# Moving the softmax division from the residual phases into the attention phases, and the next batch's query and key loads from SP to ACT

## The chip, the cores and the metric

The kernel runs on one core of a Trainium2 chip. The metric is the device time of one launch in microseconds (us).

## The reference

The input is x of shape 16 x 1024 x 256 (batch, tokens, features), 16 heads of 16 features. Layer normalisation has no scale and no shift. The result is four residual steps in a row:

```
x = x + causal_attention(layernorm(x), W_qkv, W_out)
x = x + ffn(layernorm(x))                  # one 256x256 product, int4-rounded weight plus a rank-16 term, plus bias
x = x + grouped_attention(layernorm(x))    # rotary positions, 4 key/value heads, no mask
x = x + ffn(layernorm(x))                  # the same weights again
```

Both attentions are softmax(q k) v. In the kernel, the sum of a query's exponentials comes out of the same matmul as the weighted values, and the division by that sum is done later. This division is what the change moves.

## The kernel before, in words

The program has six phases, one after the other, with all engines meeting between them: the weights, a projection to q, k and v (tiles named t1_), the causal attention (a_), a residual phase (t2_: output projection, FFN, and q, k and v of the second attention), the second attention (b_), and a last residual phase (t3_). The profile drops the digit, so t_ stands for t1_, t2_ and t3_. Data between phases lies in HBM scratch tensors: q_parts, k_parts, v, attended, recip, x_mid.

An attention phase works on 64 groups: 16 batches of 4 groups of 4 heads. Each engine's program for a group is a *window*, written out by hand in `attention_phase`:

- TensorE (PE) goes through slots (20 in the causal attention, 32 in the other). In a slot it computes transposed scores for two heads (`transposed_scores`, tile scores_t), one or two units of plain scores of a later group (`max_unit`, tile scores), from which row maxima are taken, and one or more products with the values (`weigh_values`, tile out_acc). The order is fixed. The transposed scores of a slot wait until ACT has finished with those of the slot before but for one head.
- ACT takes the exponential of each scores_t (tile probs), and twice a group copies out_acc to out_tile. Rows 0 to 15 of each 32 hold a head's weighted values, rows 16 to 31 hold its sum 16 times.
- VectorE (DVE) reduces each unit of scores to row maxima. Units use two PSUM buffers.
- GpSimd (POOL) hides later keys in the causal attention, splits the maxima into two half-precision parts, and places the values of the next batch.
- SP issues all transfers. In `batch_row`, for each group: eight transfers that place the next group's maxima in q_ops, then, once PE has done the last transposed scores of the group, twelve transfers (`load`) that bring the queries and keys of the same group of the next batch, one for the values, and one store of out_tile.

A residual phase works on 32 tiles of 512 rows, in a software pipeline over `RECIP, DIVIDE, ATTEND, FFN` and the later stages. SP loads the sums, the attention output (two transfers) and x of a tile; DVE takes reciprocals; SP stores them in HBM and reads them back spread over 16 rows per head (two transfers); POOL multiplies (`divide`, tile att); PE runs the output projection (y_att), a transpose, and the FFN product (y_ffn); DVE adds the residual and takes statistics; ACT normalises. The division of a tile also waits until the normalisation offset of the tile before is there: `wait(pool, offset_ready["a"], t)`.

Of the kernel before, what the change touches and what calls it, by code (L numbers as in the profile page):

```python
# [29 lines left out]
ALU = mybir.AluOpType  # L30
ACT = mybir.ActivationFunctionType
AX = mybir.AxisListType
# [40 lines left out]
def weights_phase(nc, src, w, const):  # L73
# [4 lines left out]
    with ExitStack() as ctx:  # L78
# [37 lines left out]
        paired, rooted, bias_step, scaled, high = sem("paired"), sem("rooted"), sem("bias_step"), sem("scaled"), sem("qkv_high")  # L116

        with nc.Block() as block:
# [80 lines left out]
            def _(act):  # L199
                act.wait_ge(summed, 1)  # L200
                nc.scalar.activation(norm_a[:, :], sums_a[:, :], ACT.Sqrt).then_inc(rooted, 1)
                act.wait_ge(paired, 1)
# [11 lines left out]
            def _(dve):  # L214
                done = [0]

                def then(ins):
# [20 lines left out]
                                        AX.X, ALU.add).then_inc(paired, 1)  # L238
# [307 lines left out]
def residual_phase(nc, tag, w, const, x_in, x_out, attended, recip_scr, out_w, project=None):  # L546
# [4 lines left out]
    RECIP, DIVIDE, ATTEND, FFN = range(4)  # L551
# [10 lines left out]
    with ExitStack() as ctx:  # L562
# [8 lines left out]
        sums, recip = four("sums", [P, BANK // 8]), four("recip", [P, BANK // 8])  # L571
        att, recip_wide = four("att", [P, EC, BANK]), four("recip_wide", [P, EC, BANK])
# [13 lines left out]
        loaded, recip_stored, wide_loaded, x2_stored = sems("loaded"), sem("recip_stored"), sems("wide_loaded"), sems("x2_stored")  # L586
        recip_ready, att_ready, y_att_ready = sem("recip_ready"), sem("att_ready"), sem("y_att_ready")
# [4 lines left out]
        rstd_done = {m: sem(f"rstd_done_{m}") for m in norms}  # L592
# [22 lines left out]
        with nc.Block() as block:  # L615
            @block.sync
            def _(sp):
                def load(t, r, k):
                    b, half, row = rows_of(t, r, k)
                    cols = slice(half * BANK, (half + 1) * BANK)  # L620
                    wait(sp, recip_ready, t - 1)
                    apart(sp, const["spare"])
                    rows = attended[bass.ds(b * NG * P, NG * P), cols]
                    sp.dma_start(sums[k][:, :], rows.rearrange("(h r) (c t) -> h r c t", r=32, c=8)[:, D, :, :])\  # L624
                        .then_inc(loaded[k % 2], 16)
                    wait(sp, y_att_ready, t - 3)
                    apart(sp, const["spare"])
                    for c in range(EC):
                        src = attended[bass.ds((b * NG + 2 * c) * P, 2 * P), cols]
                        sp.dma_start(att[k][:, c, :], src.rearrange("(h r) t -> h r t", r=32)[:, 0:D, :])\  # L630
                            .then_inc(loaded[k % 2], 16)
                    wait(sp, x1_ready, t - 3)
                    apart(sp, const["spare"])
                    sp.dma_start(x_tile[k][:, :, :], x_in[bass.ds(row, BANK), :].rearrange("(s p) e -> p s e", p=P))\
                        .then_inc(loaded[k % 2], 16)

                def store_recip(t, r, k):
                    b, half, row = rows_of(t, r, k)
                    sp.wait_ge(recip_ready, t + 1)
                    apart(sp, const["spare"])  # L640
                    sp.dma_start(recip_scr[bass.ds(b * H, H), half * BANK:(half + 1) * BANK]
                                 .rearrange("h (c t) -> h c t", c=8), recip[k][:, :]).then_inc(recip_stored, 16)

                def spread_recip(t, r, k):
                    b, half, row = rows_of(t, r, k)
                    wait(sp, att_ready, t - 1)
                    apart(sp, const["spare"])
                    sp.wait_ge(recip_stored, 16 * (t + 1))
                    apart(sp, const["spare"])
                    for c in range(EC):  # L650
                        src = recip_scr[bass.ds(b * H + 8 * c, 8), half * BANK:(half + 1) * BANK]
                        sp.dma_start(recip_wide[k][:, c, :],
                                     src.rearrange("h (a t) -> h a t", a=1).broadcast_to([8, D, BANK]))\
                            .then_inc(wide_loaded[k % 2], 16)
# [26 lines left out]
                load(0, 0, 0)  # L681

                def body(i, n, u):
                    ahead, recips = tile_at(i, n, u, RECIP - 1), tile_at(i, n, u, RECIP)
                    multiply, rotate = tile_at(i, n, u, MULTIPLY), tile_at(i, n, u, ROTATE)
                    if recips:
                        store_recip(*recips)
                    if ahead:
                        load(*ahead)
                    if recips:  # L690
                        spread_recip(*recips)
# [24 lines left out]
            def _(pe):  # L716
# [20 lines left out]
                def out_projection(t, r, k):  # L737
                    pe.wait_ge(att_ready, t + 1)
# [136 lines left out]
            def _(pool):  # L875
                def divide(t, r, k):

                    wait(pool, offset_ready["a"], t)
                    pool.wait_ge(wide_loaded[k % 2], 16 * EC * (2 * r + k // 2 + 1))
                    nc.gpsimd.tensor_tensor(att[k][:, :, :], att[k][:, :, :], recip_wide[k][:, :, :], ALU.mult)\  # L880
                        .then_inc(att_ready, 1)

# [20 lines left out]
                def body(i, n, u):  # L903
                    division, attend = tile_at(i, n, u, DIVIDE), tile_at(i, n, u, ATTEND)
                    rotate = tile_at(i, n, u, ROTATE)
                    if project and rotate:
                        turn_pairs(*rotate)
                    if division:
                        divide(*division)
# [6 lines left out]
            def _(dve):  # L916
                def reciprocals(t, r, k):
                    dve.wait_ge(loaded[k % 2], 16 * (EC + 2) * (2 * r + k // 2 + 1))
                    wait(dve, recip_stored, 16 * (t - 3))
                    nc.vector.reciprocal(recip[k][:, :], sums[k][:, :]).then_inc(recip_ready, 1)  # L920

                def spread_of(m, src, t, r, k):
                    for s in range(SUB):
                        nc.vector.bn_stats(stats[m][:, s, :], src[:, s, :]).then_inc(stats_done[m], 1)  # L924
                    for s in range(SUB):
                        dve.wait_ge(stats_done[m], SUB * t + s + 1)
# [3 lines left out]
                def scale_and_offset(m, t, r, k):  # L930
                    wait(dve, norm_ready[m], t)
                    dve.wait_ge(std_ready[m], t + 1)
                    nc.vector.reciprocal(rstd[m][:, :], std[m][:, :]).then_inc(rstd_done[m], 1)  # L933
                    dve.wait_ge(rstd_done[m], t + 1)
# [46 lines left out]
                def body(i, n, u):  # L981
                    recips, attend = tile_at(i, n, u, RECIP), tile_at(i, n, u, ATTEND)
                    multiply, rotate = tile_at(i, n, u, MULTIPLY), tile_at(i, n, u, ROTATE)
                    if recips:
                        reciprocals(*recips)
# [20 lines left out]
def attention_phase(nc, tag, const, q_scr, k_scr, v_scr, out_scr, causal, shared_kv, layer):  # L1006
# [42 lines left out]
    TURN_AFTER = U // 6  # L1049
    SLOTS = NB * PAIRS  # L1050
# [27 lines left out]
    with ExitStack() as ctx:  # L1078
# [9 lines left out]
        out_tile = [sb(f"out_tile{k}", [P, T]) for k in range(2)]  # L1088
# [21 lines left out]
        out_copied = sem("out_copied")  # L1110
        out_stored = [sem(f"out_stored{k}") for k in range(2)]

        with nc.Block() as block:
            @block.sync
            def _(sp):
                def load(b, g):
                    for side in range(2):
                        for k in range(len(Q_PARTS)):
                            at = SIDE * side + D * k
                            src = q_scr[bass.ds((b * PARTS + Q_PARTS[k]) * E + g * G * D, G * D), :]  # L1120
                            src = src.rearrange("(jj side d) t -> side d jj t", side=2, d=D)[side]
                            sp.dma_start(q_ops[g][at:at + D, :, :], src).then_inc(qk_loaded[g], 16)
# [377 lines left out]
```

## Time and profile before

| what | value |
|---|---|
| median of 3 runs | 5321.46 us (5320.57 to 5321.76) |
| the profiled execution | 5321.78 us, its span 5320.1 us |
| PE busy | 4826.4 us (91%) |
| DVE busy | 4719.9 us (89%) |
| ACT busy | 4199.1 us (79%) |
| POOL busy | 1248.4 us (23%) |
| mean granted TensorE clock | 0.974 |

The phases can be told apart on the timeline: the causal attention runs from about 343 to 1961 us, the first residual phase to about 2495, the second attention to 4945, the last residual phase to the end. A share of busy time over the whole span mixes them, so each has to be read for itself.

### The profile page before, as it was taken

To read this page: it belongs to the slowest core of one execution; us is meant where nothing else is said; L and a number is where in the kernel's file an instruction comes from. 1 tells how busy PE (TensorE), PEld (TensorE's weight loads), DVE (VectorE), ACT (ScalarE), POOL (GpSimd) and SP (SyncE) were. 2 spreads that over 40 slices of the span, in tenths; PEclk is the share of its full clock that TensorE was granted. 3 is DMA by queue.
4 is the path that set the end of the run, shared out by engine and by line. 5 is a ranking of instruction groups with operands and counts; after the bars stand their busy time and mean duration, and the time that the engine had idled before them with its cause. 6 is when DMAs were issued, how large, how long until landed. Compare 5 with 4: busy or idle time off the path is not lost. (4 is left out here: it accounts for less than half of the span.)

```text
span 5320.1 us, 125582 instructions
## 1 busy us (share of the span) xinstructions
PE 4826.4 (91%) x46168; PEld 1762.4 (33%) x46168; DVE 4719.9 (89%) x9072; ACT 4199.1 (79%) x8044; POOL 1248.4 (23%) x2879
## 2 busy tenths in 40 slices
PE   7978898888888969997899999999999999999587
PEld 4632222222222226774122222222222222222466
DVE  7879999999999948998999999999999999997244
ACT  3538888888888865664699999999999999999333
POOL 0004444344344436776000000000000000000244
PEclk8979999999999989998899999999999999999899
DMA  5742222222222226664011101111110111110465
GB/s 174 244 141 66 70 62 68 68 62 73 62 65 71 62 61 202 200 200 116 23 31 36 37 29 37 29 37 33 33 38 29 37 30 36 38 29 23 144 211 172
DMA packets 364375, 422.41 MB, mean 79 GB/s; under 512 B 113456, under 2 KB 258384, under 8 KB 363760
## 3 DMA queue, kind: packets, MB, share of 16 engines
q1 hardware_dynamic: 363760, 414.38, 26.6%
q8 instruction: 365, 5.98, 0.5%
q14 instruction: 250, 2.05, 0.1%
HBM read 233.73 MB, written 178.26 MB: 77 GB/s over the span
## 5 line engine op out<-in xcount | busy, mean ns | idle before, releaser
L1415 DVE TENSOR_REDUCE b_bank_max<-b_scores 128x2 f32<-128x1024 f32 x2048 | 2339.1, 1218 | 38.8 <-PE b_scores L1257 38.6
L1363 ACT ACTIVATE b_probs<-b_scores_t 128x512 f32<-128x512 f32 x4096 | 2226.7, 597 | 164.0 <-PE b_scores_t L1270 79.3
L1363 ACT ACTIVATE a_probs<-a_scores_t 128x512 f32<-128x512 f32 (+1 forms) x2560 | 1284.1, 555 | 292.4 <-PE a_scores_t L1270 266.8
L1288 PE MATMUL b_out_acc<-b_probs,b_v_ones 128*32 128x256 f32 x16384 | 1309.2, 391 | 45.8 <-issue 24.1
L1409 DVE CUSTOM_DVE_ANT_0 a_added<-a_scores,hide 128x128 bf16<-128x128 f32 (+3 forms) x2048 | 910.1, 487 | 92.8 <-PE a_scores L1257 72.8
L1257 PE MATMUL b_scores<-b_k_ops,b_q_ops 48*128 48x512 f16 x4096 | 793.1, 384 | 44.4 <-DVE b_bank_max L1415 26.1
L1270 PE MATMUL b_scores_t<-b_q_ops,b_k_ops 50*128 50x512 f16 x4096 | 801.0, 387 | 17.0 <-ACT b_probs L1363 14.2
L1288 PE MATMUL a_out_acc<-a_probs,a_v_ones 128*32 128x256 f32 (+1 forms) x10240 | 763.5, 370 | 2.1 <-ACT a_out_tile L1346 2.1
L1206 POOL TENSOR_SCALAR_AFFINE_SELECT a_probs<-a_probs 128x128 f32<-128x128 f32 x2048 | 556.6, 292 | 607.7 <-ACT a_probs L1363 598.1
L1257 PE MATMUL a_scores<-a_k_ops,a_q_ops 48*128 48x512 f16 (+3 forms) x3072 | 521.0, 336 | 129.8 <-DVE a_bank_max L1415 55.1
L1415 DVE TENSOR_REDUCE a_bank_max<-a_scores 128x2 f32<-128x1024 f32 x512 | 624.4, 1219 | 10.7 <-PE a_scores L1257 1.9
L1288 PEld LDWEIGHTS b_out_acc<-b_probs,b_v_ones 128*32 128x32 f32 x16384 | 324.6, 108 | 911.6 <-issue 496.8
L1270 PE MATMUL a_scores_t<-a_q_ops,a_k_ops 50*128 50x512 f16 (+3 forms) x3072 | 468.9, 329 | 64.8 <-ACT a_probs L1363 45.3
L1270 PEld LDWEIGHTS b_scores_t<-b_q_ops,b_k_ops 50*128 50x128 f16 x4096 | 198.9, 93 | 903.3 <-ACT b_probs L1363 867.4
L1195 POOL COPY b_v_ones<-b_v_in 128x128 f32<-128x128 f32 x64 | 18.5, 290 | 1388.1 <-DMA b_v_in<-v_b 1275.1
L1257 PEld LDWEIGHTS a_scores<-a_k_ops,a_q_ops 48*128 48x128 f16 x3072 | 150.7, 93 | 534.8 <-DVE a_bank_max L1415 140.3
L1288 PEld LDWEIGHTS a_out_acc<-a_probs,a_v_ones 128*32 128x32 f32 x10240 | 203.5, 108 | 347.1 <-issue 272.1
L1270 PEld LDWEIGHTS a_scores_t<-a_q_ops,a_k_ops 50*128 50x128 f16 x3072 | 136.4, 93 | 309.8 <-ACT a_probs L1363 249.5
L880 POOL TENSOR_TENSOR t_att<-t_att,t_recip_wide 128x1024 f32<-128x1024 f32 x64 | 161.6, 2525 | 320.9 <-DVE t_offset_a L935 210.2
L1215 POOL TENSOR_SCALAR b_row_shift<-b_row_max 128x32 f32<-128x32 f32 x64 | 18.4, 288 | 915.5 <-DVE b_row_max L1392 915.5
L727 PE MATMUL t_y_ffn<-w_ffn,t_flip_f 128*128 128x256 f32 x1024 | 231.6, 379 | 1.3 <-DVE t_x L955 1.3
L1257 PEld LDWEIGHTS b_scores<-b_k_ops,b_q_ops 48*128 48x128 f16 x4096 | 205.8, 96 | 69.6 <-DVE b_bank_max L1415 50.0
(159 smaller groups left out, 4045.4 us busy)
## 6 DMA issues: line engine op xcount, KB each, us to landing
t_x_tile<-in_x SPq DMA_DIRECT2D x64, 512.0 KB, 4.2
attended_a<-a_out_tile SPq DMA_DIRECT2D x64, 512.0 KB, 3.8
attended_b<-b_out_tile SPq DMA_DIRECT2D x64, 512.0 KB, 2.7
a_q_ops<-q_parts_a SPq DMA_DIRECT2D x384, 64.0 KB, 2.7
a_k_ops<-k_parts_a SPq DMA_DIRECT2D x384, 64.0 KB, 2.8
b_q_ops<-q_parts_b SPq DMA_DIRECT2D x384, 64.0 KB, 2.2
q_parts_a<-t_part SPq DMA_DIRECT2D x128, 128.0 KB, 3.4
k_parts_a<-t_part SPq DMA_DIRECT2D x128, 128.0 KB, 2.7
```

The costliest lines, as they stand in the source:

```text
L727: mm = nc.tensor.matmul(dst[:, s, :], lhs[:, c, s * P:(s + 1) * P], rhs[:, c, :], start=(c == 0 and not begun), stop=(c == EC - 1), skip_g ...
L880: nc.gpsimd.tensor_tensor(att[k][:, :, :], att[k][:, :, :], recip_wide[k][:, :, :], ALU.mult)\
L1195: nc.gpsimd.tensor_copy(v_ones[g][:, :, :, 0:D], v_in[g][:, :, :, :]).then_inc(v_ready, 1)
L1206: nc.gpsimd.affine_select(out=diagonal, in_=diagonal, compare_op=ALU.is_ge, fill=0.0, base=0, pattern=[[1, P]], channel_multiplier=-1).the ...
L1215: nc.gpsimd.tensor_scalar(row_shift[:, :], row_max[g % 2][:, :, :, :].rearrange("p s j i -> p (s j i)"), 1.0 / SHIFT, None, ALU.mult).then ...
L1257: mm = nc.tensor.matmul(scores[(g * U + n) % SM][:, side, 0:hi - lo], q_ops[g][rows, jj, P * i:P * (i + 1)], k_ops[g][rows, jj % KP, lo:hi ...
L1270: mm = nc.tensor.matmul(scores_t[(G * NB * g + first + side) % ST][:, at:at + hi - lo], k_ops[g][rows, jj % KP, P * i:P * (i + 1)], q_ops[ ...
L1288: mm = nc.tensor.matmul(out_acc[32 * j:32 * j + 32, to:to + queries], v_ones[g][:, i, j % KH, :], probs[(g * NB + n) % NB_BUF][:, j, at:at ...
L1363: nc.scalar.activation(probs[(g * NB + n) % NB_BUF][:, j, 0:WIDTH[n]], scores_t[(G * NB * g + x) % ST][:, 0:WIDTH[n]], ACT.Exp, scale=unsc ...
L1409: ins = nc.vector.tensor_tensor_reduce(added[2 * (n % SM) + side][:, 0:hi - lo], bank[:, side, 0:hi - lo], const["hide"][:, BANK - (hi - l ...
L1415: ins = nc.vector.tensor_reduce(dst, bank[:, :, 0:hi - lo], AX.X, ALU.max)
```

## The change

In the attention phases, the division is done for each group before its store. `load_sums` gathers the four rows of sums from out_tile (one transfer, SBUF to SBUF) into a tile of 128 x 32; DVE takes the reciprocal (`reciprocals`, inside its window for a later group); `spread_recip` stores it to HBM and reads it back, 32 rows a head, into recip_wide (one transfer each way); POOL multiplies out_tile by recip_wide (`divide`); SP stores the result. There are four out_tile buffers in place of two. The twelve query and key loads of the next batch are issued by ACT at the end of its window, not by SP.

In the residual phases, the stages RECIP and DIVIDE are gone, with the loads of sums, the reciprocals, their store and spread, and POOL's multiplication. Loads run two tiles ahead, and the output projection waits for the loads alone. Some semaphores are merged.

```
-    RECIP, DIVIDE, ATTEND, FFN = range(4)
+    ATTEND, FFN = range(2)
+    AHEAD = 2
...
                 def out_projection(t, r, k):
-                    pe.wait_ge(att_ready, t + 1)
+                    pe.wait_ge(loaded[k], (EC + 1) * 16 * (r + 1))
                     wait(pe, x1_ready, t)
                     rows_times(y_att, att[k], out_w, y_att_ready)
...
-                def divide(t, r, k):
-
-                    wait(pool, offset_ready["a"], t)
-                    pool.wait_ge(wide_loaded[k % 2], 16 * EC * (2 * r + k // 2 + 1))
-                    nc.gpsimd.tensor_tensor(att[k][:, :, :], att[k][:, :, :], recip_wide[k][:, :, :], ALU.mult)\
-                        .then_inc(att_ready, 1)
...
+    RECIP_AFTER = U // 4
+    RECIPS = 1
...
+        def load(queue, b, g):
+            for side in range(2):
+                for k in range(len(Q_PARTS)):
...
+                    queue.dma_start(q_ops[g][at:at + D, :, :], src).then_inc(qk_loaded[g], 16)
...
+                    queue.dma_start(k_ops[g][at:at + D, :, :], src).then_inc(qk_loaded[g], 16)
...
+                def load_sums(group):
+
+                    out = out_tile[group % NG]
                     sp.wait_ge(out_copied, HALVES * (group + 1) + 1)
+                    wait(sp, recip_ready, RECIPS * group)
                     apart(sp, const["spare"])
+                    sp.dma_start(sums[:, :], out[D:P:2 * D, :].rearrange("j (a c) -> j a c", c=32))\
+                        .then_inc(sums_loaded, 16)
+
+                def spread_recip(group):
+
+                    rows = recip_scr[bass.ds(group * G, G), :]
+                    sp.wait_ge(recip_ready, RECIPS * (group + 1))
+                    apart(sp, const["spare"])
+                    sp.dma_start(rows.rearrange("j (a c) -> (j a) c", c=32), recip[:, :]).then_inc(recip_stored, 16)
+                    wait(sp, divided, group)
+                    sp.wait_ge(recip_stored, 16 * (group + 1))
+                    apart(sp, const["spare"])
+                    sp.dma_start(recip_wide[:, :],
+                                 rows.rearrange("j (o t) -> j o t", o=1).broadcast_to([G, 2 * D, T]))\
+                        .then_inc(wide_loaded, 16)
...
                 def batch_row(b, last):
                     for g in range(NG):
+                        group = b * NG + g
                         if g + 1 < NG:
                             place_max(b, g + 1)
                         elif not last:
                             place_max(b + 1, 0)
+                        if group >= 1:
+                            spread_recip(group - 1)
+                        load_sums(group)
                         if not last:
-                            sp.wait_ge(scores_t_ready, NB * G * (b * NG + g + 1))
-                            apart(sp, const["spare"])
-                            load(b + 1, g)
-                            sp.wait_ge(v_ready, b * NG + g + 1)
+                            sp.wait_ge(v_ready, group + 1)
                             apart(sp, const["spare"])
                             load_v(b + 1, g)
-                        store(b, g)
...
+                        if group >= 2:
+                            store(group - 2)
...
+                def divide(group):
+
+                    out = out_tile[group % NG]
+                    pool.wait_ge(wide_loaded, 16 * (group + 1))
+                    apart(pool, const["spare"])
+                    nc.gpsimd.tensor_tensor(out[:, :], out[:, :], recip_wide[:, :], ALU.mult).then_inc(divided, 1)
...
                     if not last or g + 1 < NG:
                         split_maxima(b + (g + 1) // NG, (g + 1) % NG)
+                    if group >= 2:
+                        divide(group - 2)
+                        if group - 2 + NG < BATCH * NG:
+                            place_v((group - 2) // NG + 1, (group - 2) % NG)
                     hide_later_keys(b, g, range(NB // 2, NB))
...
                             nc.scalar.activation(probs[(g * NB + n) % NB_BUF][:, j, 0:WIDTH[n]],
                                                  scores_t[(G * NB * g + x) % ST][:, 0:WIDTH[n]],
                                                  ACT.Exp, scale=unscale[G * g + j]).then_inc(probs_ready, 1)
+                    if b + 1 < BATCH:
+                        act.wait_ge(scores_t_ready, NB * G * (group + 1))
+                        apart(act, const["spare"])
+                        load(act, b + 1, g)
...
+                def reciprocals(group):
+
+                    dve.wait_ge(sums_loaded, 16 * (group + 1))
+                    wait(dve, recip_stored, 16 * group)
+                    apart(dve, const["spare"])
+                    nc.vector.reciprocal(recip[:, :], sums[:, :]).then_inc(recip_ready, 1)
...
+                        if group >= 3 and n == RECIP_AFTER:
+                            reciprocals(group - 3)
                         dve.wait_ge(scores_ready, U * group + n + 1)
```

## Rows read from the trace of the kernel before

**Rows 1.** Busy time by engine in one stretch of each phase.

```profile
core 0: us, PE busy (x) PEld busy (x) DVE busy (x) ACT busy (x) POOL busy (x), PEclk, DMA share, GB/s
1000.00:1600.00 600.00, 538.57 (x6210) 166.34 (x6210) 566.39 (x1796) 503.29 (x1019) 244.86 (x878) 1.00 0.24 67
2100.00:2300.00 200.00, 200.00 (x885) 140.99 (x884) 195.09 (x478) 137.05 (x258) 158.39 (x95) 1.00 0.69 202
3000.00:4000.00 1000.00, 976.75 (x10342) 237.27 (x10340) 988.11 (x917) 955.21 (x1777) 27.86 (x108) 1.00 0.12 34
5000.00:5200.00 200.00, 162.00 (x787) 136.89 (x786) 98.73 (x252) 65.31 (x115) 88.52 (x38) 0.98 0.69 207
```

**Rows 2.** Timeline at a window's end, second attention: start, us, engine, line, operation.

```profile
3000.03 12.38 ACT L1363 ACTIVATE b_probs<-b_scores_t 128x512 f32<-128x512 f32 x22
...
3011.39 0.33 SPq L1122 DMA_DIRECT2D b_q_ops<-q_parts_b  x1
3011.76 0.42 SPq L1128 DMA_DIRECT2D b_k_ops<-k_parts_b  x1
...
3013.06 4.43 ACT L1363 ACTIVATE b_probs<-b_scores_t 128x512 f32<-128x512 f32 x8 [0.64 <-PE b_scores_t L1270]
...
3013.71 0.39 PE L1270 MATMUL b_scores_t<-b_q_ops,b_k_ops 50*128 50x512 f16 x2
...
3017.26 0.42 SPq L1128 DMA_DIRECT2D b_k_ops<-k_parts_b  x1
```

**Rows 3.** Timeline at a window's end, causal attention.

```profile
1220.35 0.66 ACT L1363 ACTIVATE a_probs<-a_scores_t 128x256 f32<-128x256 f32 x2 [0.28 <-PE a_scores_t L1270]
1220.41 0.33 SPq L1122 DMA_DIRECT2D a_q_ops<-q_parts_a  x1
...
1221.38 1.08 ACT L1363 ACTIVATE a_probs<-a_scores_t 128x512 f32<-128x512 f32 x2 [0.36 <-PE a_scores_t L1270]
...
1221.96 0.28 PE L1257 MATMUL a_scores<-a_k_ops,a_q_ops 48*128 48x256 f16 x2 [0.62 <-DVE a_bank_max L1409]
...
1223.12 3.35 ACT L1363 ACTIVATE a_probs<-a_scores_t 128x512 f32<-128x512 f32 x6 [0.66 <-PE a_scores_t L1270]
...
1225.46 0.42 SPq L1128 DMA_DIRECT2D a_k_ops<-k_parts_a  x1
```

**Rows 4.** PE timeline, first residual phase: the same product in two tiles.

```profile
2026.92 1.88 PE L765 MATMUL t_proj<-t_flip_q,w_kv_b 128*128 128x512 f32 x4
...
2045.73 3.48 PE L765 MATMUL t_proj<-t_flip_q,w_kv_b 128*128 128x512 f32 x4 [3.56 <-ACT t_plain L835]
```

**Rows 5.** Busy time by engine there; the column after POOL's is the granted clock.

```profile
2040.00:2043.00 3.00, 2.17 (x6) 0.62 (x4) 2.97 (x5) 0.84 (x3) 2.82 (x3) 1.00 0.85 252
2043.00:2046.00 3.00, 0.27 (x1) 0.28 (x2) 2.96 (x11) 2.67 (x6) 2.34 (x1) 1.00 0.77 259
2046.00:2049.00 3.00, 3.00 (x4) 0.93 (x4) 2.97 (x10) 2.80 (x6) 0.93 (x1) 0.51 0.62 197
```

**Rows 6.** The chain that ended last, last residual phase: start, us, what.

```profile
4948.24 0.58 SPq L624
...
4950.32 6.92 DMA t_x_tile<-x_mid
...
4961.80 8.78 DMA t_recip_wide<-recip_b
...
4973.04 6.22 PE t_y_att L727 x16
...
5181.28 2.36 POOL t_att L880
5183.69 3.73 PE t_y_att L727 x16
5187.44 1.24 DVE t_x L941
...
5191.33 2.36 POOL t_att L880
```

**Rows 7.** PE groups by form, 2100 to 2400 us: count, busy us, mean ns.

```profile
L727 PE MATMUL t_y_ffn<-w_ffn,t_flip_f 128*128 128x256 f32 x336 | 76.0, 379 | 0.0
...
L727 PE MATMUL t_y_att<-w_outT,t_att 128*128 128x256 f32 x320 | 72.4, 379 | 0.0
...
L720 PE MATMUL t_flipped<-ident,t_norm_a 128*128 128x128 f32 x160 | 20.7, 273 | 0.0
```

**Rows 8.** DVE reciprocals by form: count, busy us, mean ns, idle before.

```profile
L920 DVE RECIPROCAL t_recip<-t_sums 128x64 f32<-128x64 f32 x64 | 35.4, 553 | 197.3 <-DMA t_x_tile<-x_mid 124.7 <-DMA t_x_tile<-in_x 72.6
...
L933 DVE RECIPROCAL t_rstd_a<-t_std_a 128x4 f32<-128x4 f32 x64 | 11.0, 173 | 15.3 <-ACT t_std_a L813 15.2
```

**Rows 9.** Transfers by tensor: count, size, us from issue to landing.

```profile
attended_b<-b_out_tile SPq DMA_DIRECT2D x64, 512.0 KB, 2.7
...
recip_b<-t_recip SPq DMA_DIRECT2D x32, 32.0 KB, 3.5
```

**Rows 10.** Timeline at the end of the second attention.

```profile
4944.38 0.58 ACT L1346 COPY b_out_tile<-b_out_acc 128x512 f32<-128x512 f32 x1 [1.24 <-PE b_out_acc L1288]
4945.06 0.33 SPq L1150 DMA_DIRECT2D attended_b<-b_out_tile  x1
4948.17 1.28 ACT L813 ACT_TABLE_LOAD   x1 [3.20 <-PEq L1113]
```

More of the change, by code:

```diff
@@ L634, in load @@
                     sp.dma_start(x_tile[k][:, :, :], x_in[bass.ds(row, BANK), :].rearrange("(s p) e -> p s e", p=P))\
[L635 to L654, printed above, removed]
+                        .then_inc(loaded[k], 16)
                 def store_x(t, r, k):
@@ L679, in store_v @@
                         .then_inc(v_stored, 16)
[L681 removed]
+                for t in range(AHEAD):
+                    load(t, t // 4, t % 4)
                 def body(i, n, u):
[L684 removed]
+                    ahead = tile_at(i, n, u, ATTEND - AHEAD)
                     multiply, rotate = tile_at(i, n, u, MULTIPLY), tile_at(i, n, u, ROTATE)
[L686 to L687 removed]
                     if ahead:
                         load(*ahead)
[L690 to L691 removed]
                     if project and rotate:
@@ L1115, in _ @@
             def _(sp):
[L1116 to L1122, printed above, removed]
-                            src = k_scr[bass.ds((b * PARTS + K_PARTS[k]) * NG * KH * D + g * KH * D, KH * D), :]
-                            if shared_kv:
-                                src = src.rearrange("(jj d) t -> d jj t", d=D)
-                            else:
-                                src = src.rearrange("(jj side d) t -> side d jj t", side=2, d=D)[side]
-                            sp.dma_start(k_ops[g][at:at + D, :, :], src).then_inc(qk_loaded[g], 16)
                 def load_v(b, g):
@@ L1187, in _, with place_v @@
                     nc.gpsimd.memset(v_ones[g][:, :, :, D:2 * D], 1.0).then_inc(ones_ready, 1)
-                def place_v(b, g, before=None):
+                def place_v(b, g):
                     pool.wait_ge(v_loaded[g], 16 * (b + 1))
-                    if before is not None:
-                        pool.wait_ge(probs_free, NP * (before * NG + g + 1))
+                    wait(pool, probs_free, NP * ((b - 1) * NG + g + 1))
                     apart(pool, const["spare"])
@@ L1344, in copy_out @@
                     if h == 0:
-                        act.wait_ge(out_stored[g % 2], 16 * (b * NG // 2 + g // 2 + 1))
-                    nc.scalar.copy(out_tile[g % 2][:, h * BANK:(h + 1) * BANK], out_acc[:, :]).then_inc(out_copied, 1)
+                        wait(act, out_stored[g % 2], 16 * (group // 2 - 1))
+                    nc.scalar.copy(out_tile[g][:, h * BANK:(h + 1) * BANK], out_acc[:, :]).then_inc(out_copied, 1)
                 def window(b, g, before):
@@ L1427, in _ @@
                 turn_maxima(BATCH - 1, NG - 1)
+                for group in range(BATCH * NG - 3, BATCH * NG):
+                    reciprocals(group)
 def build(nc, x, qkvT, outT, q_b, k_b, v_b, out_b, ffn, bias, lora_aT, lora_b, cos_q, sin_q, cos_k, sin_k, out):
```

94 lines of the change are left out of this document (46 added, 48 removed).

## The prediction

> **What bounds the kernel now.** I read first the busy time by engine in a stretch of each phase [rows 1], because the shares of the whole span mix phases with different limits. In the second attention DVE is busy 988 of 1000 us, ACT 955 and PE 977: three engines are full, and nothing long fits into any of them for free. In the causal attention DVE is the fullest (566 of 600), PE follows (539), ACT has more room (503 of 600). In the first residual phase PE is busy 200 of 200. In the last residual phase no engine is full (PE 162 of 200), so something runs in a loop there.
>
> The chain that ended last names that loop [rows 6]: POOL multiplies (2.36 us), PE projects (3.73), DVE adds (1.24) and takes statistics, and POOL's next multiplication starts 5191.33 - 5181.28 = 10.05 us after the last, because it waits for the offset of the tile before. The same view shows how long such a phase takes to fill: 4973.04 - 4948.24 = 24.8 us from the first load to the first projection, with two round trips to memory (x lands after 6.92 us, the spread reciprocals after 8.78).
>
> Then I looked at the timeline where a window ends in the attentions, since the change adds work to ACT just there. SP issues the twelve loads from 3011.39 to 3017.26 + 0.42, one every 0.46 us and one of them slower, 6.3 us in all [rows 2]; in the causal attention from 1220.41 to 1225.88, 5.5 us [rows 3]. SP is free at this time. ACT is not: it does its last exponentials until 3012.41 and begins the next window's at 3013.06, 0.64 us later [rows 2].
>
> **The twelve loads on ACT.** The exponentials behind them in ACT's program can't start before the twelfth is issued, and PE is behind ACT: in the second slot of a window its transposed scores wait for the first exponential of the window. DVE is behind PE, with two units of scores in hand. The trace has no transfer issued by ACT. The nearest row is SP's 0.46 us each, the same for 64 KB and 32 KB loads; below, the price could be near nothing. I take SP's price, since the rows show the time to be a matter of the issuing queue: SP can't start the next one sooner though it waits for nothing.
>
> *Second attention, 60 windows with loads.* Issued from 3011.39, the loads let ACT go on at about 3017.7 in place of 3013.06: 4.6 us late; 3.8 where no issue is slow; 5.6 if the first can only go out when the last exponential has ended (3012.41). I take 4.5. ACT and DVE are full, so nothing of it is made up.
>
> *Causal attention, 60 windows.* ACT goes on at 1225.9 in place of 1221.38. The second slot's transposed scores, which were done at 1223.12 and so started near 1222.7, now start after the first exponential, near 1226.5: PE is 3.8 us late. At 1221.96 PE had been waiting for DVE, so DVE holds two units, about 2 us of work by its 24 units a window, and needs a new one near 1224.0; it gets it 0.7 us after PE starts, near 1227.2. DVE loses 3.2 us (bounds 1.8 if both units are spare, 4.5 if none).
>
> *The clock.* PE now idles 3.8 to 4.5 us in each of these windows. The first residual phase shows what follows such a gap: after 3.56 us of idleness a product took 3.48 us where it had taken 1.88 [rows 4], and the granted clock was 0.51, the lower of the two levels [rows 5]. That is 1.6 us of PE time. In the second attention PE is as full as the others, so I take 1.4; in the causal one it has a tenth to spare, so 1.2; bounds 0 and 1.6.
>
> So 60 x (4.5 + 1.4) = 354 us in the second attention, and 60 x (3.2 + 1.2) = 264 us in the causal one.
>
> **The division in the attentions.** DVE gets 64 reciprocals of 128x32 in each. Between 0.17 us (128x4) and 0.55 us (128x64) [rows 8] I take 0.35: 22 us in the causal attention, where DVE bounds, and 13 in the other, where ACT's stall covers part (bounds 0 and 35). I cost the rest of it at nothing. POOL's multiplication (2.4 us a group) falls in a window in which POOL is busy 245 of 600 us or 28 of 1000 [rows 1], and ahead of hiding that PE needs several slots later; without this cover it would cost at most 64 x 2.4 = 154 us in the causal attention. SP's gather, store and spread hang on an output copied two or three slots into a window and a reciprocal due some ten slots later, 12 us or more against a landing of about 3 [rows 9]; behind SP's waits stands the placing of the next maxima, due only later in the window.
>
> **The end of each attention** gets longer, for the last group goes through all of it. Before: copy at 4944.38, store at 4945.06, next phase at 4948.2 [rows 10]. Added ahead of the store: gather (2.7, as the store in rows 9), reciprocal 0.35, its store (3.5), the spread (between 2.7 for a store of the same size and the 8.8 of rows 6; I take 5) and the multiplication 2.4: 14 us, bounds 11 and 19. Twice: 28.
>
> **The residual phases.** The fill falls from 24.8 us to the two first loads, about 9 us (x issued at 4950.32 landed 6.92 later): 16 less, 9 if the loads of two tiles slow each other. Twice: 32. In the last phase the loop through POOL is cut. What is late next is PE itself: at its full pace a tile costs 76.0/21 + 72.4/20 + 20.7/20 = 8.28 us [rows 7], against 10.05; with 8.4 for small gaps, 31 x 1.65 = 51 us less. Bounds: nothing if the transfers, at 0.69 of their engines' time, hold the pace, and 55. The first residual phase keeps its pace, PE being full [rows 1]. The merged semaphores cost nothing.
>
> **The sum** against the span of 5320.1: 354 + 264 + 22 + 13 + 28 - 32 - 51 = +598, so 5918; the execution is 1.7 us longer than its span, so 5920. The profiled execution (5321.78) and the median (5321.46) agree, so nothing is to be corrected between them. With all bounds on one side: +281 and +888.
>
> **Rivals.** *The issue on ACT is cheap.* ACT might send the transfers out while its exponentials run, or at a fraction of SP's price. Then both stalls go, and 22 + 13 + 28 - 32 - 51 = -20: 5302, faster. For it: ACT idles 45 us in 1000 in the second attention and 97 in 600 in the causal one [rows 1], and the last two exponentials (1 us) can cover something. Against it: twelve of them have to fit, so it decides only under some 0.15 us each, a third of the only row. The Trainium skill has a rule on this side ("DMA: Bandwidth & Descriptors", the section "Issuing engines are not separate DMA queues"): starting transfers from another engine saves only its initiating time, which it calls usually small next to the transfer. By that rule the sum is this rival's 5302; here the rows do not agree, as the twelve issues take 5.5 to 6.3 us in the queue while one load lands in a few us. Chance 0.12.
>
> *A middle price,* 0.2 us an issue: 2.4 us in the queue, some 1.4 and 0.9 us lost a window, 60 x 2.3 - 20 = +118: 5440. Chance 0.08.
>
> *The stall without the clock.* If the granted clock holds, 60 x (1.4 + 1.2) = 156 goes away: 5764. For it: the last residual phase has a PE gap of over 2 us in every tile and a clock of 0.98 [rows 1]. Against it: rows 4 and 5, where the gap was shorter than the ones expected. Chance 0.33.
>
> *The residual gain does not come,* because transfers or DVE's order hold 10 us a tile: 51 more than the forecast; it goes with any of the others and lies inside the range.
>
> **How the numbers follow.** The forecast with stall and clock has 0.47. A measurement of this kernel tells about 0.2% (10.6 us) from no change. All cases but the cheap issue are slower by far: 0.88, cut to 0.86 for what I have overlooked. Of the cheap issue, whose terms could add up to 5270 to 5330, most is faster: 0.10, and 0.04 within 0.2%. The two likeliest alone reach from about 5650 to 6090; the range is drawn down to 5480, to take in most of the way to the middle price, and up to 6080.
>
> **What would show it.** In the trace after: twelve transfer issues on ACT's queue at about 0.46 us each at the end of a window, ACT idle about 4.5 us there, and DVE idle 3 to 5 us behind PE; a granted clock below 1.00 in the attentions; windows near 43 us in the second attention; no POOL work in the last residual phase's chain, tiles 8.4 us apart; the last store of each attention some 14 us later behind its copy. I am wrong if ACT's issues are far shorter than SP's, if ACT goes on with exponentials between them, or if DVE stays busy at the windows' ends.

## The result, and the profile after

The changed kernel takes 6036.95 us (median of 4 runs, 6030.16 to 6041.06) against 5321.61 us for the kernel before in the same session (4 runs, 5320.57 to 5327.84): a ratio of 1.134, 95% interval 1.1321 to 1.136. It is slower by 715 us. The profiled execution took 6035.02 us.

The top of the profile's page of the changed kernel: the busy time of each engine, and the granted clock in 40 slices of the span.

```profile
span 6033.3 us, 126092 instructions
PE 5103.2 (85%) x46168; PEld 1793.4 (30%) x46168; DVE 4730.2 (78%) x9136; ACT 4205.5 (70%) x8044; POOL 1375.8 (23%) x2943
PEclk8978888888888888999799999899899999989999
```

DVE and ACT do as much as before (4719.9 and 4199.1 us), spread over 713 us more. PE is busy 277 us longer, with no product added: the same products took longer. The clock row has eights all through the causal attention and now and then one in the second, where [rows 1] had 1.00 in both. So the time went into waiting and into a lower clock, not into work.

To place it, I took the copies of out_tile from the timeline, two in each window, as marks through both spans:

| stretch | before, us | after, us | difference | predicted |
|---|---|---|---|---|
| start to the first copy of the causal attention | 391.9 | 393.5 | +1.6 | 0 |
| causal attention, first to last copy | 1568.7 | 1951.5 | +382.9 | +286 |
| to the first copy of the second attention | 629.8 | 619.9 | -9.9 | -2 |
| second attention, first to last copy | 2354.1 | 2777.4 | +423.3 | +367 |
| last copy to the end | 375.7 | 291.1 | -84.7 | -53 |
| sum | 5320.1 | 6033.3 | +713.2 | +598 |

A window with loads, from its first copy to the first copy of the next window, grew on average from 24.75 to 31.13 us in the causal attention and from 37.14 to 44.19 us in the second (60 windows each; window lengths below are taken in the same way). The last three windows of each attention, which have no loads behind them but do have the division, kept their length (24.7 and 37.0 us for the two full ones). This alone points to the loads and away from the division.

The timeline where a window of the second attention ends, in the changed kernel; it answers to [rows 2]. Columns: start, us, engine, line, operation, and in brackets the idle time before it and what ended that.

```profile
3325.72 7.97 ACT L1359 ACTIVATE b_probs<-b_scores_t 128x512 f32<-128x512 f32 x14
...
3333.18 0.31 ACTq L1079 DMA_DIRECT2D b_q_ops<-q_parts_b  x1
3333.51 0.45 ACTq L1085 DMA_DIRECT2D b_k_ops<-k_parts_b  x1
3333.59 0.59 ACT L1359 ACTIVATE b_probs<-b_scores_t 128x512 f32<-128x512 f32 x1
...
3334.99 1.29 ACTq L1079 DMA_DIRECT2D b_q_ops<-q_parts_b  x1
...
3339.14 0.45 ACTq L1085 DMA_DIRECT2D b_k_ops<-k_parts_b  x1
3339.70 1.09 ACT L1359 ACTIVATE b_probs<-b_scores_t 128x512 f32<-128x512 f32 x2 [5.52 <-issue]
3340.36 0.61 PE L1266 MATMUL b_scores_t<-b_q_ops,b_k_ops 50*128 50x512 f16 x2 [5.34 <-ACT b_probs L1359]
...
3341.01 1.09 ACT L1359 ACTIVATE b_probs<-b_scores_t 128x512 f32<-128x512 f32 x2 [0.21 <-PE b_scores_t L1266]
...
3341.43 1.23 DVE L1424 TENSOR_REDUCE b_bank_max<-b_scores 128x2 f32<-128x1024 f32 x1 [5.55 <-PE b_scores L1253]
...
3343.05 1.08 ACT L1359 ACTIVATE b_probs<-b_scores_t 128x512 f32<-128x512 f32 x2 [0.96 <-PE b_scores_t L1266]
...
3344.84 1.08 ACT L1359 ACTIVATE b_probs<-b_scores_t 128x512 f32<-128x512 f32 x2 [0.70 <-PE b_scores_t L1266]
```

ACTq is ACT's issuing queue. Twelve issues run from 3333.18 to 3339.59, 6.4 us, as long as the same twelve took on SP. The first ones go out while the last exponentials still run, and then ACT stands for 5.52 us with nothing to wait for but its own queue ("issue"). PE stands behind ACT and DVE behind PE, for about the same time (5.34 and 5.55 us). Then comes a second loss: ACT catches up with PE and waits 0.21, 0.96 and 0.70 us more for scores.

The reason is in the busy time by engine around it, which answers to [rows 5]; the column after POOL's is the granted clock.

```profile
3326.00:3334.00 8.00, 8.00 (x86) 1.93 (x84) 8.00 (x8) 7.73 (x15) 0.00 (x0) 1.00 0.17 56
3334.00:3340.00 6.00, 1.02 (x12) 0.16 (x8) 1.88 (x2) 0.48 (x2) 0.00 (x0) 0.81 0.40 110
3340.00:3343.00 3.00, 2.64 (x16) 0.47 (x16) 1.23 (x1) 1.88 (x4) 0.00 (x0) 0.50 0.05 16
3343.00:3346.00 3.00, 3.00 (x26) 0.61 (x24) 2.17 (x2) 2.25 (x5) 0.00 (x0) 0.74 0.00 0
```

PE idles, the granted clock falls to 0.50, the lower of the two levels, and two heads' transposed scores take 0.61 us where they took 0.39.

In the causal attention, answering to [rows 3]:

```profile
1210.92 0.31 ACTq L1079 DMA_DIRECT2D a_q_ops<-q_parts_a  x1
...
1216.97 1.08 ACT L1359 ACTIVATE a_probs<-a_scores_t 128x512 f32<-128x512 f32 x2 [5.47 <-issue]
1217.62 0.61 PE L1266 MATMUL a_scores_t<-a_q_ops,a_k_ops 50*128 50x512 f16 x2 [4.27 <-ACT a_probs L1359]
1218.16 1.08 PE L1284 MATMUL a_out_acc<-a_probs,a_v_ones 128*32 128x256 f32 x8
...
1219.17 0.61 PE L1253 MATMUL a_scores<-a_k_ops,a_q_ops 48*128 48x512 f16 x2
...
1219.97 0.69 DVE L1418 CUSTOM_DVE_ANT_0 a_added<-a_scores,hide 128x512 bf16<-128x512 f32 x1 [5.32 <-PE a_scores L1253]
```

The waits over the whole span say how often this happens: engine and line, what it waited for, us in all, times, longest.

```profile
DVE a_added L1418 <- PE a_scores L1253: 433.2, 283, 14.2
DVE b_bank_max L1424 <- PE b_scores L1253: 432.2, 268, 10.4
...
ACT a_probs L1359 <- issue: 322.5, 60, 6.6
...
ACT b_probs L1359 <- issue: 309.1, 60, 6.1
```

ACT's wait for its own queue comes exactly 60 times in each attention, once for each window with loads, and takes 5.4 and 5.2 us on average. DVE's waits for scores in the kernel before were far smaller:

```profile
DVE a_added L1409 <- PE a_scores L1257: 72.8, 129, 14.4
...
DVE b_bank_max L1415 <- PE b_scores L1257: 38.6, 88, 10.3
```

The last residual phase did what the change meant it to. The chain that ended last there, answering to [rows 6]:

```profile
5761.03 0.62 SPq L623
...
5762.39 7.15 DMA t_x_tile<-x_mid
5769.59 6.31 PE t_y_att L698 x16
...
5989.56 0.87 PE t_flipped L691 x8
5990.43 3.46 PE t_y_ffn L698 x16
5993.89 3.45 PE t_y_att L698 x16
5997.34 0.87 PE t_flipped L691 x8
```

POOL's multiplication is gone from the chain; it is PE alone, 3.45 + 0.87 + 3.46 = 7.78 us a tile. The fill is 5769.59 - 5761.03 = 8.6 us in place of 24.8. In the middle of the phase, from 5800 to 5900 us, PE is busy 100 of 100 us at a granted clock of 1.00.

### The profile page after: what moved, and what is told of

Read it like the earlier page. It is cut to its first block and busy times, and to the rows that moved or that the text cites. A ratio compares the mean times of both kernels' runs of the same rounds, so it can differ in the third digit from the quotient of the medians.

```text
span 6033.3 us, 126092 instructions
## 1 busy us (share of the span) xinstructions
PE 5103.2 (85%) x46168; PEld 1793.4 (30%) x46168; DVE 4730.2 (78%) x9136; ACT 4205.5 (70%) x8044; POOL 1375.8 (23%) x2943
## 5 line engine op out<-in xcount | busy, mean ns | idle before, releaser
L1284 PE MATMUL b_out_acc<-b_probs,b_v_ones 128*32 128x256 f32 x16384 | 1375.9, 409 | 36.8 <-ACT b_out_tile L1342 21.7
L1266 PE MATMUL b_scores_t<-b_q_ops,b_k_ops 50*128 50x512 f16 x4096 | 843.1, 408 | 305.8 <-ACT b_probs L1359 303.0
L1253 PE MATMUL b_scores<-b_k_ops,b_q_ops 48*128 48x512 f16 x4096 | 836.5, 405 | 44.1 <-DVE b_bank_max L1424 26.1
L1284 PE MATMUL a_out_acc<-a_probs,a_v_ones 128*32 128x256 f32 (+1 forms) x10240 | 845.1, 406 | 9.9 <-ACT a_out_tile L1342 8.9
L1266 PE MATMUL a_scores_t<-a_q_ops,a_k_ops 50*128 50x512 f16 (+3 forms) x3072 | 522.5, 367 | 309.6 <-ACT a_probs L1359 294.9
L1253 PE MATMUL a_scores<-a_k_ops,a_q_ops 48*128 48x512 f16 (+3 forms) x3072 | 564.8, 364 | 107.6 <-DVE a_bank_max L1418 54.3
L1266 PEld LDWEIGHTS a_scores_t<-a_q_ops,a_k_ops 50*128 50x128 f16 x3072 | 154.4, 100 | 583.7 <-ACT a_probs L1359 505.2
L897 DVE TENSOR_TENSOR t_x<-t_y_att,t_x_tile 128x1024 f32<-128x1024 f32 x64 | 78.4, 1224 | 164.3 <-PE t_y_att L698 164.3
L698 PEld LDWEIGHTS t_y_ffn<-w_ffn,t_flip_f 128*128 128x128 f32 x1024 | 192.1, 190 | 29.5 <-DVE t_x L911 1.7
```

The source lines that it names most:

```text
L698: mm = nc.tensor.matmul(dst[:, s, :], lhs[:, c, s * P:(s + 1) * P], rhs[:, c, :], start=(c == 0 and not begun), stop=(c == EC - 1), skip_g ...
L897: nc.vector.tensor_tensor(x1[k][:, :, :], y_att[:, :, :], x_tile[k][:, :, :], ALU.add)\
L1253: mm = nc.tensor.matmul(scores[(g * U + n) % SM][:, side, 0:hi - lo], q_ops[g][rows, jj, P * i:P * (i + 1)], k_ops[g][rows, jj % KP, lo:hi ...
L1266: mm = nc.tensor.matmul(scores_t[(G * NB * g + first + side) % ST][:, at:at + hi - lo], k_ops[g][rows, jj % KP, P * i:P * (i + 1)], q_ops[ ...
L1284: mm = nc.tensor.matmul(out_acc[32 * j:32 * j + 32, to:to + queries], v_ones[g][:, i, j % KH, :], probs[(g * NB + n) % NB_BUF][:, j, at:at ...
```

## The experiments

**One: the change with the loads back on SP.** If ACT's queue is the cause, the rest of the change is a gain.

```
                             spread_recip(group - 1)
+                        if not last:
+                            sp.wait_ge(scores_t_ready, NB * G * (group + 1))
+                            apart(sp, const["spare"])
+                            load(sp, b + 1, g)
                         load_sums(group)
...
-                    if b + 1 < BATCH:
-                        act.wait_ge(scores_t_ready, NB * G * (group + 1))
-                        apart(act, const["spare"])
-                        load(act, b + 1, g)
```

> The changed kernel with one part undone: the twelve query and key loads of a window are issued by SP again, between the spread of the reciprocals and the gather of the sums; the division stays in the attentions. Theory (the loss is ACT's time for the twelve issues and the clock that falls after it): windows go back to 24.7 us in the causal attention and 37.0 to 37.5 in the other, both attentions lose nothing beside 5 to 20 us for the division, and the gain in the residual phases stays: 5320 - 85 - 10 plus those, 5225 to 5250 us, faster than the kernel before. Rival (the division's own transfers, reciprocals and multiplications hold the attentions up): windows stay longer by 1 us or more, 5350 us or above.

Measured: 5229.82 us (5224.71 to 5232.75), as expected, against 5324.28 for the kernel before in that session, a ratio of 0.9819 (0.9803 to 0.9836), so 1.8% less time. The timeline at a window's end:

```profile
3006.43 0.33 SPq L1079 DMA_DIRECT2D b_q_ops<-q_parts_b  x1
...
3007.78 4.43 ACT L1363 ACTIVATE b_probs<-b_scores_t 128x512 f32<-128x512 f32 x8 [0.64 <-PE b_scores_t L1270]
...
3008.24 1.60 SPq L1079 DMA_DIRECT2D b_q_ops<-q_parts_b  x1
...
3012.67 0.42 SPq L1085 DMA_DIRECT2D b_k_ops<-k_parts_b  x1
```

ACT goes on after 0.64 us, as in [rows 2], and the windows last 24.77 and 37.13 us on average. So the issuing queue, with what follows from it, accounts for 6036.95 - 5229.82 = 807 us, and all the rest of the change for -94 us.

**Two: the kernel before with only the loads on ACT.** The mirror image, to see that the loss does not need the division.

```
                         if not last:
-                            sp.wait_ge(scores_t_ready, NB * G * (b * NG + g + 1))
-                            apart(sp, const["spare"])
-                            load(b + 1, g)
...
+                    if b + 1 < BATCH:
+                        act.wait_ge(scores_t_ready, NB * G * (group + 1))
+                        apart(act, const["spare"])
+                        load(act, b + 1, g)
```

> The kernel before with this one part of the change done: ACT issues the twelve loads at the end of its window; the division stays in the residual phases. Theory: the whole loss of the attentions is there, 383 + 423 us, so 6110 to 6140 us, windows of 30 to 31 and 44 us. Rival (the loads on ACT cost so much only because the division's transfers run beside them): windows shorter by 1 us or more, below 6000 us.

Measured in one run: 6113.18 us, as expected, with a mean granted clock of 0.901 and windows of 31.18 and 43.88 us. The loss is 789 us (against 5324.28) without any division in the attentions. Both halves of the change are told apart from both sides, and they add up: -94 and +789 make 695 of the 715.

**Three: six loads on ACT, six on SP.** Is the loss proportional to ACT's share of the issues?

```
-        def load(queue, b, g):
-            for side in range(2):
+        def load(queue, b, g, sides=(0, 1)):
+            for side in sides:
...
+                            load(sp, b + 1, g, (1,))
...
-                        load(act, b + 1, g)
+                        load(act, b + 1, g, (0,))
```

> The changed kernel with six of the twelve loads on ACT and six on SP. Theory (time of the queue, and a clock that falls only after a long gap of PE): ACT stands still for some 2.7 us in place of 5.5, PE's gap is about 2.5 us and the granted clock mostly holds; the second attention loses 2.1 to 2.6 us a window against 7.0 for twelve, the causal one 0.5 to 1.5 against 6.4, so 5390 to 5480 us from 5230. Rival (the loss goes with the number of issues): half of 806 us, near 5630. Rival (any load at that place costs the same): 6030.

Measured in one run: 5547.79 us, mean clock 0.944, windows of 27.27 and 39.90 us. That is outside what I expected, and below what a loss in proportion to the issues would give: six issues cost 318 us more than none. The larger part of the miss is in the causal attention, where a window lost 2.5 us in place of 0.5 to 1.5. In this window of the second attention, 38.6 us long, the two queues issue at the same time, and each has a slow one:

```profile
2999.03 1.51 SPq L1079 DMA_DIRECT2D b_q_ops<-q_parts_b  x1
2999.09 1.45 ACTq L1079 DMA_DIRECT2D b_q_ops<-q_parts_b  x1
...
3001.13 4.43 ACT L1363 ACTIVATE b_probs<-b_scores_t 128x512 f32<-128x512 f32 x8 [2.83 <-issue]
3001.79 0.39 PE L1270 MATMUL b_scores_t<-b_q_ops,b_k_ops 50*128 50x512 f16 x2 [2.65 <-ACT b_probs L1363]
```

Here the granted clock stayed at 1.00 behind a PE gap of 2.65 us. It did not in all windows: from 400 to 2110 us, in the causal attention, its mean was 0.93, and from 2740 to 5250 us, in the second, 0.97, where both attentions of experiment one have 1.00. I had expected it to hold mostly.

**Four: all twelve loads on ACT, but one at a time,** each between two exponentials of the next window. If what hurts is a block of issues ahead of the exponentials, and not ACT's issuing as such, this should cost nothing.

```
+                    steps = iter(())
+                    if before and before[0] + 1 < BATCH:
+                        act.wait_ge(scores_t_ready, NB * G * group)
+                        apart(act, const["spare"])
+                        steps = load_steps(act, before[0] + 1, before[1])
...
+                            if (LOADS * (x + 1)) // (G * NB) > (LOADS * x) // (G * NB):
+                                next(steps, None)
```

> The changed kernel with all twelve loads on ACT, but one by one, spread evenly between the exponentials of the next window. Theory (the loss is the block: ACT's queue issues one transfer of 0.45 us while an exponential of 0.57 us still runs, so single issues hide, and PE has no long gap): 5230 to 5330 us, clock near 0.97. Rival (each issue takes its 0.45 us from ACT wherever it stands): 60 x 5.5 us in the second attention where ACT is full, and about 1.5 us a window in the causal one, 5600 to 5700 us.

Measured: 5228.23 us (5224.56 to 5232.44), ratio 0.9819 (0.9802 to 0.9835), the same as with the loads on SP, and 1.8% less than the kernel before. ACT's timeline:

```profile
2999.70 1.28 ACT L1368 ACTIVATE b_probs<-b_scores_t 128x512 f32<-128x512 f32 x2
...
3000.44 0.32 ACTq L1085 DMA_DIRECT2D b_k_ops<-k_parts_b  x1
3000.88 3.44 ACT L1368 ACTIVATE b_probs<-b_scores_t 128x512 f32<-128x512 f32 x6
```

The issue starts while the exponential ahead of it runs and is over before that one ends: the next exponential starts at 3000.88, the exponentials' group before ended at 2999.70 + 1.28 = 3000.98, so ACT does not stand there. An issue of 0.32 us fits under an exponential of 0.59, and it need not wait for the exponentials ahead of it in the program to end: in the changed kernel the first issue of a block started at 3333.18, before the last exponential ahead of it, at 3333.59.

**Five: PE kept busy through part of the gap.** The rival was that the clock holds. To price the clock, I let PE repeat the first transposed scores of a window eleven times; the loads stay on ACT.

```
-                def transposed_scores(b, g, n, jj):
+                def transposed_scores(b, g, n, jj, times=1):
...
-                    for i, lo, hi, at in BLOCKS[n][1]:
+                    for i, lo, hi, at in BLOCKS[n][1] * times:
...
+                        transposed_scores(b, g, slot // PAIRS, slot % PAIRS, 11 if slot == 0 and before and before[0] + 1 < BATCH else 1)
```

> The changed kernel, with PE doing the first slot's transposed scores of each window that follows loads eleven times over (ten times for nothing, 4.3 us), so that it has work while ACT issues. Theory (of the 6.4 and 7.0 us a window, some 1.5 us are the clock at its lower level after PE's gap): the granted clock holds near 0.97, windows shorten to about 42.5 us in the second attention and 29 in the causal one, 5840 to 5900 us although PE does 120 times 4.3 us more. Rival (all of it is the time of ACT's queue): windows as long as in the changed kernel or longer, since the first slot's own units come 4.3 us later: 6030 us or above.

Measured in one run: 6000.36 us, mean clock 0.925, windows of 30.96 and 43.75 us. It lies between the two cases that I had expected. The extra products were too short to fill the gap:

```profile
3319.53 2.55 PE L1266 MATMUL b_scores_t<-b_q_ops,b_k_ops 50*128 50x512 f16 x22
...
3324.49 3.34 ACT L1359 ACTIVATE b_probs<-b_scores_t 128x512 f32<-128x512 f32 x6 [4.61 <-issue]
3325.14 0.39 PE L1266 MATMUL b_scores_t<-b_q_ops,b_k_ops 50*128 50x512 f16 x2 [2.27 <-ACT b_probs L1359]
```

22 products take 2.55 us together, where two alone take 0.39; PE still idled 2.27 us, and the clock of the 3 us from 3325 on was 0.76. This run settles nothing about the clock.

**Six: three loads on ACT, nine on SP.** Some issues can go out under the last exponentials and in the 0.64 us in which ACT waits anyway; if so, a few cost nothing.

```
+                            load(sp, b + 1, g, (0,), "k")
+                            load(sp, b + 1, g, (1,))
...
-                        load(act, b + 1, g)
+                        load(act, b + 1, g, (0,), "q")
```

> The changed kernel with three of the twelve loads on ACT, nine on SP. Theory (the first issues go out while the last exponentials run; the rest stops ACT for 0.46 us each; the clock falls only after a long gap): ACT is late by less than 0.7 us, PE's gap is about 1.2 us and the clock holds; 5230 to 5290 us. Rival (loss in proportion to the number of issues): a quarter of 806 us, about 5430.

Measured in one run: 5248.17 us, as expected, with windows of 24.78 and 37.37 us. Three issues cost 18 us, six 318, twelve 807. That is no fixed price per transfer; it fits a block that has to outgrow its cover, and then a clock that falls too.

**Seven: as five, with twenty repetitions,** so that they fill PE's gap. The edit is shown against experiment five.

```
-                        transposed_scores(b, g, slot // PAIRS, slot % PAIRS, 11 if slot == 0 and before and before[0] + 1 < BATCH else 1)
+                        transposed_scores(b, g, slot // PAIRS, slot % PAIRS, 20 if slot == 0 and before and before[0] + 1 < BATCH else 1)
```

> The change, with the first transposed scores of each window that has loads behind it computed twenty times instead of once (38 extra matmuls, about 0.116 us each by the run with eleven, so 4.4 us of extra work that lies in PE's gap; the result stays the same). Theory: ACT's stall of 5.5 us stays, PE's gap shrinks from 5.3 and 4.3 us to under 1 us, the granted clock holds at 1.00 in nearly all windows and what is lost behind the gap goes; windows near 42.6 us in the second attention (37.1 + 5.5) and 29 to 30 in the causal one; in all 5830 to 5930. Rival, the slow products behind the gap have nothing to do with PE's idleness, or DVE and ACT alone set the loss: windows stay at 44 and 31, in all 5990 to 6040.

Measured in one run: 5833.69 us, as expected, with a mean clock of 0.972 and windows of 29.58 and 42.35 us. The timeline at a window's end, and the busy time by engine there:

```profile
3225.99 4.49 PE L1266 MATMUL b_scores_t<-b_q_ops,b_k_ops 50*128 50x512 f16 x40
...
3231.32 4.43 ACT L1359 ACTIVATE b_probs<-b_scores_t 128x512 f32<-128x512 f32 x8 [4.99 <-PE b_out_acc L1284]
3231.98 0.39 PE L1266 MATMUL b_scores_t<-b_q_ops,b_k_ops 50*128 50x512 f16 x2 [0.71 <-ACT b_probs L1359]
```

```profile
3226.00:3230.50 4.50, 4.50 (x42) 2.26 (x42) 0.90 (x1) 0.33 (x1) 0.00 (x0) 1.00 0.48 117
3230.50:3234.00 3.50, 2.79 (x34) 0.70 (x32) 2.60 (x3) 2.58 (x5) 0.00 (x0) 1.00 0.19 52
```

ACT still stands for 4.99 us (the releaser named is not the cause: the twelve issues run until 3231.22), but the clock is 1.00 behind it and eight exponentials follow without a gap. PE does 4.1 us more work in each window (4.49 us in place of 0.39), and the kernel is 203 us faster than the changed one. Over the attentions the mean clock rose from 0.86 to 0.98 (causal) and from 0.92 to 1.00. So 203 us is the price of the clock, from this one run; it may be a little more, since single causal windows still took up to 32.4 us. What is left over experiment one, 5834 - 5230 = 604 us, is ACT's queue: 60 x (42.35 - 37.13) = 313 us in the second attention and 60 x (29.58 - 24.77) = 289 in the causal one.

## Why the prediction was right, and where its sizes were off

The direction and the mechanism were as predicted: the stall of ACT behind its twelve issues is the largest part, the clock comes on top, and the residual phases give back a little. One step inside it, in the causal attention, failed. The sum came out at +713 us of span, against +598 forecast, inside the range. Step by step:

- **The price of an issue on ACT** was taken from SP's queue, 0.46 us. On ACT it is 0.44 to 0.45 with about 0.03 between, and one slow one: 6.4 us for twelve against 6.3 in [rows 2]; the 18 blocks between 3000 and 3800 us took 6.1 to 6.8. Right. The two rivals with cheap issues fall with it.
- **The stall in the second attention** was predicted as 4.5 us a window; it is 5.2 (experiments seven and one). The timeline's 5.52 us of idleness less the 0.64 that was there before gives 4.9. Mis-sized: 43 us over all windows.
- **The stall in the causal attention** was the worst-sized term: 3.2 us a window predicted, 4.8 measured, 97 us over all windows. The step that failed is the one by which DVE gets its next unit of scores 0.7 us after PE starts again. PE starts at 1217.62, but a product with the values stands ahead of the next scores (1218.16, 1.08 us at the low clock), these come at 1219.17, and DVE goes on at 1219.97, 2.35 us after PE. It had idled 5.32 us, more than PE's 4.27; the upper bound of 4.5 was too low as well.
- **The clock**: 1.4 and 1.2 us a window, 156 us, against 203 measured (1.84 and 1.55 us). The rival of a clock that holds is refuted for the changed kernel, whose clock was 0.50 behind the gap; experiment seven, which makes that rival's case by hand, takes 5834 us, where it gave 5764. The last residual phase, with its PE gaps and a mean clock of 0.98 [rows 1], had spoken for that rival, but the mean hid that the clock fell there too: in the tile at 5049.67 of the kernel before, y_att took 5.41 us in place of 3.72 behind a gap of 1.99 us, with a clock of 0.72 from 5051 to 5055.
- **The reciprocals on DVE**: each takes 0.34 to 0.35 us, as predicted, but the 35 us in the sum were wrong. With the loads on SP the causal attention is 2.4 us longer between its first and last copy and the second one not at all. DVE had 34 of 600 us idle in the causal attention [rows 1], and 0.35 us in a window of 24.7 fit into that; a full-looking engine was taken for one that bounds.
- **The rest of the division at nothing**: right, as the same 2.4 and 0.0 us show, with POOL's 64 multiplications at 2.36 us each in both attentions.
- **The ends of the attentions**: from the last copy to the next phase's first load 3.9 us before, 18.8 after in both, so 15 against 14 predicted. Right.
- **The fills**: 24.8 became 8.6 us, and 25.0 became 7.5; 16 each was predicted. Right.
- **The loop of the last phase**: -51 predicted. From the first to the last output projection of the phase it is -83: 31 tiles went from 10.42 us on average to 7.73. Both ends of the difference were mis-sized. Three tiles of the kernel before, those in which the clock fell, took 11.7 us, and the first three 11.4 to 12.6, so the 10.05 of [rows 6] is not the mean; and 8.28 us of PE work was read from a phase in which other products run between [rows 7], where PE now does a tile in 7.78.
- Between the attentions some 7 us more were gained than the two terms give; this was not followed up.
- With all bounds on the low side, the terms as given add up to +271, not +281; the range was drawn below both.

The terms that were too small on the loads (189 us in all: 807 against 618) and those that were too dear on the rest (-94 against -20) partly cancel. That the sum missed by only 115 us of span is in part luck.

The Trainium skill's rule ("DMA: Bandwidth & Descriptors", section "Issuing engines are not separate DMA queues") calls the time to initiate a transfer usually small relative to the transfer. For one transfer here this holds, 0.44 us against 2.3 to 5.5 us from issue to landing; the sum by it, 5302 us, is 735 us away from the measurement, as twelve in a row stand in ACT's program with its exponentials behind them (experiment one). Experiment four agrees with the rule: with the loads on ACT one at a time, the time is within 2 us of that with SP.

The Trainium skill ("Perfetto Trace Analysis", section "DMA Instruction — HWDGE (DVE, Sync)") describes for such a transfer a sequencer that is taken until the descriptors are generated, and free for the next instruction only then. The trace agrees for ACT's queue: 0.44 us each, one after the other, and no exponential that stands behind them until the last is done.

## What to carry to other kernels

Where a full compute engine issues transfers, count the issues in its program like instructions, find what stands behind the block, and ask whether another queue is idle at that moment; SP was, and 807 us hung on it. If the engine has to issue them, put them singly between its long instructions: twelve under a window's exponentials cost nothing, in a block ahead of them 13.5 us for each pair of windows (one of either attention). A stall that reaches PE can be paid twice: here 203 us for the clock came on top of 604 for the queue.

## What the runs showed of the hardware beyond that

- ACT's queue and SP's have nearly the same price for an issue in a block (0.44 to 0.45 and 0.42 us), and it is the same for 32 KB and 64 KB. Spread singly between exponentials, an issue on ACT took 0.31 to 0.32 us (medians).
- Some issues of a block are slower, on either queue (1.29 us at 3334.99 on ACT in the changed kernel, 1.60 at 3008.24 on SP in experiment one). Between 3000 and 3800 us each of the 18 blocks on ACT has at least one of 0.8 to 1.8 us, but only 7 of the 22 blocks on SP. With both queues issuing at once, both were slow at the same moment (experiment three, 1.51 and 1.45 us). What they wait for was not tried.
- The length of PE's gap did not by itself decide on the clock: behind 2.65 us it stayed at 1.00 in a window of experiment three, behind 2.27 us it fell in one of experiment five. In the last residual phase of the kernel before it fell behind 1.99 us and stayed at 1.00 in the tile before, behind 2.00 us. No run here tries what makes the difference.
- Issued by ACT, the causal attention's query loads landed after 5.0 us in place of 2.7, with the key loads at 5.5 in place of 2.8; those of the second attention after 2.3 and 2.5 in place of 2.2 and 2.0 (medians). Apart from the first transfers of each phase, PE waited for none of them.
